# First pass and recurrent stages of a graph network in one block, and another order in attention

## The edit

The first pass moves into the block of the recurrent stages; its tensors become pieces of the stages' buffers (x rows in `run_marks`, sides in `n`, edges in `diff`, statistics in `rz`, PSUM banks in `gates`, `turn` and `aside`). A query is loaded once, to one partition, and spread to 100 partitions by a matmul with a selecting matrix. The moments of x are made in two parts (units 0 to 99 inside the pass, the rest behind it), with Newton steps on VectorE in place of ScalarE's root. The ranks are decoded at unit 6 of the first stage. In attention the projections of a tile start every 256 columns, so that one instruction reads three tiles, and z of the unit before is taken ahead of the next exponential.

```diff
+        pick_query = sb("pick_query", [JOIN_ROWS, RANK_TILES])
+                nc.gpsimd.affine_select(out=pick_query[:], in_=ones[0:JOIN_ROWS, 0:RANK_TILES], compare_op=ALU.is_equal, fill=0.0, base=-Q_ROW,
+                                        pattern=[[0, RANK_TILES]], channel_multiplier=1).then_inc(ident_set, 1)
...
-        with phase() as st:
-            x_rows = sb("x_rows", [P, X_RING, U * C // P], stack=st)
...
+            x_rows = run_marks[:].rearrange("p r e -> p (r e)").rearrange("p (s f) -> p s f", f=X_UNIT)
+            side = [piece(n, U * k, JOIN_ROWS, U) for k in range(ASK_RING)]
+            e_t = [piece(diff, U * k, C + 1, U) for k in range(E_RING)]
+            x_stats = piece(rz, 0, P, 6 * DENSE_UNITS * J).rearrange("p (t s) -> p t s", s=6)
+            asked = (turn, aside)
...
                 def load_query(v):
...
-                        sp.dma_start(query[slot][:], cols.partition_broadcast(RANK_TILES)).then_inc(q_loaded[slot], 16)
                         sp.dma_start(side[slot][Q_ROW:Q_ROW + 1, :], cols).then_inc(q_loaded[slot], 16)
...
+                def spread_query(v):
+                    if v < EDGE_UNITS:
+                        pe.wait_ge(q_loaded[v % ASK_RING], 16 * (v // ASK_RING + 1))
+                        wait(pe, sided, v - 1)
+                        nc.tensor.matmul(asked[v % 2][0:RANK_TILES, 0:U], pick_query[:], side[v % ASK_RING], start=True, stop=True).then_inc(q_spread, 1)
...
                 for v in range(EDGE_UNITS):
                     compare(v)
+                    spread_query(v + 2)
                     project(v)
                     if v:
                         add_up(v - 1)
...
+                pe.wait_ge(e_copied, EDGE_UNITS + 1)
+                pe.wait_ge(decoded, 1)
...
                 def take_sides(v):
                     if v < EDGE_UNITS:
-                        act.wait_ge(q_loaded[v % ASK_RING], 32 * (v // ASK_RING + 1))
-                        nc.scalar.activation(side[v % ASK_RING][0:RANK_TILES, :], query[v % ASK_RING][:], ACTF.Sign, bias=tile_bias[:]).then_inc(sided, 1)
+                        act.wait_ge(q_spread, v + 1)
+                        nc.scalar.activation(side[v % ASK_RING][0:RANK_TILES, :], asked[v % 2][0:RANK_TILES, 0:U], ACTF.Sign, bias=tile_bias[:]).then_inc(sided, 1)
...
-                act.wait_ge(x_step, MOMENT_STEPS)
-                nc.scalar.activation(x_moment[:, DELTA], x_moment[:, VAR], ACTF.Sqrt).then_inc(x_rooted, 1)
...
+                def row_moments(first, last, done):
+                    dve.wait_ge(x_seen, last)
+                    s, m = x_stats[:, first * J:last * J], x_moment[:, :, first * J:last * J]
+                    stats_to_moments(dve, s, m, x_step, done)
+                    dve.wait_ge(x_step, done + MOMENT_STEPS)
+                    invert_root(dve, m, x_step, done + MOMENT_STEPS)
+                    dve.wait_ge(x_step, done + X_STEPS)
...
                 for u in range(DENSE_UNITS):
...
+                    if u == X_SPLIT - 1:
+                        row_moments(0, X_SPLIT, 0)
...
                 for k in range(NORM_AHEAD):
                     norm_unit(all1, 0, k)
+                ranks_out()
+                row_moments(X_SPLIT, DENSE_UNITS, X_STEPS)
+                for u in range((DENSE_UNITS - 1 - STATS_LAG) // STATS_EVERY + 1, EDGE_UNITS):
+                    source_stats(dve, u)
...
                         if s is all1 and isinstance(i, int):
+                            if u == DECODE_AT:
+                                decode_ranks()
                             edge_moments_at(u)
...
-                        last = nc.tensor.matmul(projs[u % 2][:, j // 2, KV * (j % 2):KV * (j % 2 + 1)], hs_t[u % 2][:, P * j:P * (j + 1)], w_kv_sb[:],
+                        last = nc.tensor.matmul(projs[u % 2][:, j // 2, KV_STEP * (j % 2):KV_STEP * (j % 2) + KV], hs_t[u % 2][:, P * j:P * (j + 1)], w_kv_sb[:],
...
                 for u in range(EDGE_UNITS):
+                    if u:
+                        z_of(u - 1)
                     if u + 1 < EDGE_UNITS:
                         weigh(u + 1)
-                    if u:
-                        z_of(u - 1)
...
-                    for b, tiles in enumerate(TILES_OF_BANK):
-                        nc.vector.tensor_tensor(kq[u % 2][:, tiles], of_bank(u, b, 0), queries[:, tiles], ALU.mult).then_inc(kq_done, 1)
+                    nc.vector.tensor_tensor(kq[u % 2][:], keys_or_values(u, 0), q_all[:, u * J:(u + 1) * J, :], ALU.mult).then_inc(kq_done, 1)
...
-                    for b, tiles in enumerate(TILES_OF_BANK):
...
-                    last.then_inc(msg_ready, 1)
+                    nc.vector.tensor_tensor(mine[:, :, 0:C].rearrange("p j (h d) -> p j h d", h=HEADS),
+                                            keys_or_values(u, C).rearrange("p j (h d) -> p j h d", h=HEADS), weights, ALU.mult).then_inc(msg_ready, 1)
```

More of the change, by code:

```diff
@@ L163, in build @@
         edge_stats = sb("edge_stats", [P, 2 * E_TILES, 6])
-        until_att, until_all1 = ExitStack(), ExitStack()
+        until_att = ExitStack()
+        tile_step = sb("tile_step", [JOIN_ROWS, RANK_COLS + 1])
+        tile_bias = sb("tile_bias", [RANK_TILES, 1])
+        unit_column = sb("unit_column", [RANK_COLS + 1, 2 * EDGE_UNITS - 1])
         x_moment = sb("x_moment", [P, 5, DENSE_UNITS * J], stack=until_att)
-        tile_step = sb("tile_step", [JOIN_ROWS, RANK_COLS + 1], stack=until_all1)
-        tile_bias = sb("tile_bias", [RANK_TILES, 1], stack=until_all1)
-        unit_column = sb("unit_column", [RANK_COLS + 1, 2 * EDGE_UNITS - 1], stack=until_all1)
         src_got = [sem(f"src_got{k}") for k in range(RING)]
@@ L209, in build @@
             b_ih_at = sb("b_ih_at", [C + 1, G3], stack=st)
-            dst_next = sb("dst_next", [P, E_TILES], I32, stack=st)
+            dst_idx, dst_next = (sb(what, [P, E_TILES], I32, stack=st) for what in ("dst_idx", "dst_next"))
             runs_on = sb("runs_on", [P, E_TILES], stack=st)
@@ L582, in build @@
-        until_all1.close()
         class Stage:
@@ L685, in gather_x1 @@
                                              ).then_inc(x1_tile_got[u % RING], 16)
+        ASK_RING, E_RING, X_RING = 8, 4, 16
+        STATS_EVERY, STATS_LAG = 4, 12
+        E_SLOTS = [len(range(k, EDGE_UNITS, E_RING)) for k in range(E_RING)]
+        ASK_EVERY = 4
+        X_SPLIT, X_STEPS, DECODE_AT = 100, MOMENT_STEPS + 12, 6
         with phase() as st:
@@ L694, in build @@
             rows_a, rows_b, rz, n, diff = ring("rows_a"), ring("rows_b"), ring("rz", 2 * C), ring("n"), ring("diff")
-            run_marks = sb("run_marks", [C, R, U], stack=st)
+            run_marks = sb("run_marks", [P, R, U], stack=st)
             h_t, agg_t = ([sb(f"{what}{k}", [C + 1, U], stack=st) for k in range(2)] for what in ("h_t", "agg_t"))
@@ L704, in build, with flat, piece @@
                                      "blended", "summed", "carried", "normed_act", "normed_dve", "ones_ready", "bias_set", "n_and_x", "e_step"))
+            def flat(buf):
+                return buf[:].rearrange("p r j c -> p (r j c)")
+            def piece(buf, first, rows, cols):
+                return flat(buf)[0:rows, first:first + cols]
+            X_UNIT = U * C // P
+            x_rows = run_marks[:].rearrange("p r e -> p (r e)").rearrange("p (s f) -> p s f", f=X_UNIT)
+            side = [piece(n, U * k, JOIN_ROWS, U) for k in range(ASK_RING)]
+            e_t = [piece(diff, U * k, C + 1, U) for k in range(E_RING)]
+            e_out = [piece(diff, U * E_RING + J * C * k, P, J * C) for k in range(E_RING)]
+            x_stats = piece(rz, 0, P, 6 * DENSE_UNITS * J).rearrange("p (t s) -> p t s", s=6)
+            order = [piece(rz, 6 * DENSE_UNITS * J + U * k, RANK_COLS + 1, U) for k in range(2)]
+            counts = piece(rz, 6 * DENSE_UNITS * J + 2 * U, EDGE_UNITS, U)
+            spare = edge_moment[:].rearrange("p m t -> p (m t)")
+            found, low, mid, high, place, column = (spare[:, E_TILES * k:E_TILES * (k + 1)].bitcast(I32) for k in range(6))
+            rows_found, is_dst = (spare[:, E_TILES * k:E_TILES * (k + 1)] for k in (6, 7))
+            apart, count = [gates[0][:, k, :] for k in range(2)], gates[0][:, 2, :]
+            e_ps, turned_counts = [gates[1][:, k, :] for k in range(2)], gates[1][:, 2, :]
+            asked = (turn, aside)
+            x_loaded = [sem(f"x_loaded{k}", st) for k in range(0, X_RING, 2)]
+            x_seen, x_step = (sem(what, st) for what in ("x_seen", "x_step"))
+            q_loaded = [sem(f"q_loaded{k}", st) for k in range(ASK_RING)]
+            side_ones, q_spread, sided, parted, ordered, counted, decoded, counts_out, counts_turned = (
+                sem(what, st) for what in ("side_ones", "q_spread", "sided", "parted", "ordered", "counted", "decoded", "counts_out", "counts_turned"))
+            e_loaded = [sem(f"e_loaded{k}", st) for k in range(E_RING)]
+            e_stored = [sem(f"e_stored{k}", st) for k in range(E_RING)]
```

(181 more changed lines are left out.)

174 lines of the change are left out of this document (1 added, 173 removed).

## The computation

```python
h = relu(layernorm(x))
for i in range(3):                                # L0: gated graph layers
    m = h @ weight[i]
    agg = segment_sum(m[src], dst, 50000)
    gi = agg @ w_ih.T + b_ih;  gh = h @ w_hh.T + b_hh
    r = sigmoid(i_r + h_r);  z = sigmoid(i_z + h_z);  n = tanh(i_n + r * h_n)
    h = (1 - z) * n + z * h
x = x + h
h = relu(layernorm(x))
# L1: attention over the edges, 8 heads of 12 channels
score = exp(clip((K(h)[src] * Q(h)[dst] / sqrt(12) * E(edge_attr)).sum(-1), -5, 5))
wV = segment_sum(V(h)[src] * score, dst);  Z = segment_sum(score, dst)
x = x + wV / (Z + 1e-6)
```

## Where the time went without the edit

| | before |
|---|---|
| median of 3 runs | 1581.63 us (1580.16 to 1584.31) |
| profiled execution | 1589.7 us, span 1588.0 us |
| TensorE matmul busy | 1380.0 us (87%) |
| VectorE busy | 1338.5 us (84%) |
| ScalarE busy | 921.5 us (58%) |
| GpSimd busy | 736.6 us (46%) |

### One profiled run, no edit

How to read it: one execution, slowest core, us unless ns; L and a number is a source line. 1 busy time by engine, 2 the same in 40 slices (tenths; PEclk the granted TensorE clock), 3 DMA queues, 4 the chain that set the end, 5 groups by cost and what they waited for, 6 DMA issues and landing times. The chain is left out here.

```text
span 1588.0 us, 26452 instructions
## 1 busy us (share of the span) xinstructions
PE 1380.0 (87%) x6450; PEld 1039.7 (65%) x6450; DVE 1338.5 (84%) x3198; ACT 921.5 (58%) x1996; POOL 736.6 (46%) x735
## 2 busy tenths in 40 slices
PE   3988699999899999999999999999989954855763
PEld 1444477776677777777777777777767743844652
DVE  4778699999878799999978798989978868868884
ACT  1222599999888767777733376666643322743441
POOL 6776177775200047740000038777720006777665
PEclk9865799999999999999999999999999985566776
DMA  6997499999722266664543389999994315631220
GB/s 183 312 304 236 122 250 260 257 255 251 192 59 83 78 183 201 202 188 163 182 132 123 117 260 320 327 327 323 327 263 121 105 53 133 179 85 50 69 61 24
DMA packets 158760, 292.34 MB, mean 184 GB/s; under 512 B 26635, under 2 KB 51463, under 8 KB 158669
## 3 DMA queue, kind: packets, MB, share of 16 engines
q1 hardware_dynamic: 111187, 214.16, 40.6%
q0 software_dynamic: 38016, 66.89, 21.2%
q10 hardware_dynamic: 9466, 10.27, 2.2%
HBM read 171.18 MB, written 121.02 MB: 184 GB/s over the span
## 5 line engine op out<-in xcount | busy, mean ns | idle before, releaser
L875 PE MATMUL gates<-w_h,h_t 97*128 97x288 f32 x2952 | 841.7, 410 | 8.3 <-DVE n L1039 7.0
L875 PEld LDWEIGHTS gates<-w_h,h_t 97*128 97x128 f32 x2952 | 523.0, 190 | 126.6 <-DVE n L1039 17.5
L941 ACT ACTIVATE rz<-gates 128x576 f32<-128x576 f32 x492 | 317.6, 645 | 290.3 <-PE gates L879 176.6
L184 POOL DMA_INDIRECT src_h<-h_table,src_row x198 | 215.4, 1088 | 402.4 <-issue 402.1
L1039 DVE TENSOR_TENSOR n<-gates,rz 128x288 f32<-128x288 f32 x492 | 222.6, 453 | 114.2 <-ACT rz L941 89.7
L889 ACT ACTIVATE h_t<-turn 96x384 f32<-96x384 f32 x492 | 234.5, 477 | 9.5 <-PE turn L844 9.3
L896 ACT ACTIVATE n<-n 128x576 f32<-128x576 f32 (+1 forms) x249 | 168.1, 675 | 49.9 <-DVE n L1054 47.0
L879 PE MATMUL gates<-w_f,agg_t 97*128 97x288 f32 x594 | 193.7, 408 | 0.0
L844 PE MATMUL turn<-ident,rows_a 128*96 128x128 f32 x1083 | 178.8, 273 | 14.6 <-issue 13.1
L1074 DVE TENSOR_TENSOR diff<-rz,diff 128x576 f32<-128x576 f32 (+1 forms) x249 | 184.5, 741 | 0.0
L844 PEld LDWEIGHTS turn<-ident,rows_a 128*96 128x96 f32 x1083 | 126.3, 126 | 87.0 <-issue 37.9
(11 more groups left out here) (170 smaller groups left out, 1675.3 us busy)
## 6 DMA issues: line engine op xcount, KB each, us to landing
h_table<-n SPq DMA_DIRECT2D x162, 288.0 KB, 3.0
rows_a<-h_table SPq DMA_DIRECT2D x162, 288.0 KB
x_rows<-in_x SPq DMA_DIRECT2D x65, 288.0 KB
rows_a<-in_x SPq DMA_DIRECT2D x65, 288.0 KB
h_table<-diff POOLq DMA_DIRECT2D x65, 288.0 KB, 5.9
rows_b<-in_x SPq DMA_DIRECT2D x65, 288.0 KB
out<-n SPq DMA_DIRECT2D x65, 288.0 KB, 7.1
out<-diff POOLq DMA_DIRECT2D x65, 288.0 KB, 7.3
```

Source lines behind the costliest of these rows:

```text
L184: nc.gpsimd.indirect_dma_start(dest[:, t], None, table, bass.IndirectOffsetOnAxis(ap=idx[:, t:t + 1], axis=0)).then_inc(done, 16)
L875: last = nc.tensor.matmul(gates[par][:, j, 0:G3], h_t[par][:, P * j:P * (j + 1)], w_h[:], start=True, stop=True)
L941: nc.scalar.activation(rz[:, s.slot(k)], gates[(s.first + k) % 2][:, :, C:G3], ACTF.Sigmoid).then_inc(rz_ready, 1)
```

## A guess before measuring

It took DMA to bound the first pass's start, TensorE its end, and GpSimd the changed attention. Terms 5 + 12 - 5 + 8 = 20 us off 1582 gave 1562 us, range 1543 to 1592.

## Timing with the edit

New time over old: 0.9838, so faster.

The changed kernel takes 1558.23 us (median of 4 runs, 1552.68 to 1563.55) against 1582.97 us (1580.16 to 1586.41): a ratio of 0.9838, 95% interval 0.9816 to 0.9860, or 24.7 us less.

A forecast was written before the change was run, and what follows sets the result against it.

The forecast's parts named there:

- 5 us from the first pass: First pass: dropping the query broadcast gains 17 us, the added TensorE matmul cancels this down to 5 us gained.
- 7 us from the joining of the pass with the stages: Between first pass and stages: 12 us gained, about 5 us of it given back.
- 8 us from attention: Attention: earlier z saves 0.36 us a unit, 12 us less something at the ends, so 8 us.
- priced it by its bytes: First pass: query broadcast of 153.6 KB a unit at 302 GB/s is 0.5 us, 17 us over 33 units.
- a matmul that TensorE would be too slow for: First pass: one more 384-column matmul a unit; TensorE has room at full clock, none at half clock.
- 46 us in the worst case: First pass, other side: TensorE stays at half clock, 1.4 us more a unit, 1613 us in all; slower given 0.15.
- DMA bounding only the start of the pass and TensorE the end: First pass: DMA busy throughout 20:60 at 302 GB/s; TensorE busy 18.93 of 20 us at the end.
- The gap between the pass and the stages: From VectorE's last clipping of ranks to the first gates product: 25 us before, 13 us estimated, 12 us gained.
- What was to be given back: About 5 us lost again to decoding in a full VectorE and to Newton steps in the first pass.
- GpSimd then sets the pace at 3 x 1.28 us: Attention: with z earlier VectorE needs under 3.8 us a unit, so GpSimd's scatters set 3.84 us, from 4.2.
- the count of units that gain: Attention: 0.36 us a unit counted to 12 us, less only something at the ends, leaving 8 us.

## Afterwards

### Why the prediction was right, and which terms were not

The time fell within the range given, 24.7 us where 20 were forecast, but two of the three terms behind the sum were wrong, in opposite directions. Forecast were 5 us from the first pass, 7 us from the joining of the pass with the stages (12 less 5 given back), and 8 us from attention. Measured, taking the parts out one by one, were 13 to 20 us, 7.5 us, and 0 to 5 us. That the sum came so near is in part luck.

The main cause is the broadcast load that went out of the first pass. The prediction priced it by its bytes, 153.6 KB at 302 GB/s, 0.5 us a unit of edges and 17 us in all, and took 12 us of that off again for a matmul that TensorE would be too slow for, which left 5 us. That step failed. With the load put back beside the matmul, and read by nobody, the kernel took 1573.5 us in place of 1558.2; with the load put back in place of the matmul it took 1571.6. With the attention of before, the step from load to matmul was worth 19.5 us (1576.7 to 1557.2). The pass then needs 4.0 us a unit at 302 GB/s, as before the change, and without the load 2.9 us at 339 GB/s; VectorE, which waited 29.1 us for x rows before, no longer waits for any. So the load costs at least 1.1 us a unit, over twice its share of the bytes.

Two parts of the difference can be read. GpSimd's gathers go at a pace of their own, 33 in 40 us in either kernel, and move 1.6 MB of the 12.0 MB that went in those 40 us before. The units themselves get only the rest, 260 GB/s by this estimate, at which the load is 0.6 us and not 0.5. And the shape of the load counts. Sent to 96 partitions in place of 100, the rate was 325 GB/s, the pass ended 3.6 us sooner of the 18.9 us that the load had cost it, and the time was 1568.9 us, in a range that overlaps. The Trainium skill (DMA: Bandwidth & Descriptors, section "Why a DMA increments its semaphore by 16 and not by 1") says that a load to 100 partitions is carried by 10 of the 16 engines and one to 96 by all. The traces agree: their queue has about 10 four-byte packets for each load to 100 partitions and 16 for each to 96, read as one for each engine. But with all 16 engines most of the cost is still there, so the number of engines accounts for a fifth of it at most. Why the load lowers the whole rate beyond this stays open.

The matmul in its place was feared to cost 1.4 us a unit at half clock, and 46 us in the worst case. This rested on DMA bounding only the start of the pass and TensorE the end; the DMA engines were full up to 140 us (share 1.03), and the pass ends at 155. Beside the load the matmul cost nothing: with it the pass ended 1.3 us earlier than without. Without the load it could not be taken away, since the copies are needed; there TensorE's work with the matmul, 2.89 us a unit, is no more than 0.04 us above what VectorE needs by itself (2.85). TensorE, busy for all of 40 us between 60 and 100 us, was granted the full 2.4 GHz (1.00) there, where the mean was 0.66 before, between the levels of 1.2 and 2.4 GHz, with pauses between its matmuls. The Trainium skill (TensorE: Matmul & The Clock Gate, section "What's actually happening") says that activity releases the throttle, and this trace agrees. But the clock was not the reason for the gain: with the load back, the mean clock was 0.83 with the matmul and 0.67 without it, and the pass ended within 1.3 us of the same time. Nor is there room left: with the spreading matmul issued twice the period rose from 2.89 to 3.53 us and the pass ended 10.8 us later (1565.5 us in all, in an interval that overlaps).

The gap between the pass and the stages was forecast to shrink from 25 to 13 us, and shrank to 14.2. That mechanism was right. With this joining alone, the broadcast and the old attention kept, the kernel took 1576.7 us against 1584.2: 7.5 us less, and the lead of 10.2 us at the first product of the gates was still 12.0 us at the end of the stages. What was to be given back was mis-sized: 5 us was allowed, for decoding the ranks in the first stage and for the Newton steps in the pass (VectorE's arithmetic in place of ScalarE's root). The Newton part alone made one step of the pass 11.98 us long in place of 2.89, so by the trace it cost 9.1 us, because the pass without the load is one that VectorE fills; with the load, rows piled up meanwhile and the time was made good. That part was not run by itself. The decoding cost about a microsecond by the traces: the lead over the kernel before is 28.7 us at the first product of the first stage and 27.8 us at that of the second (410.49 against 438.25). With the joining alone nothing was lost there (10.2 and 10.3 us).

Attention was to give 8 us. That z, the sum by which attention divides, no longer makes VectorE wait, and that GpSimd then sets the pace at 3 x 1.28 us, was right: three scatters take 3.85 us in place of 4.21. From the last product of the stages to the last scatter it takes 281.7 us in the kernel before and 273.9 in the changed one, near the 8 us forecast. But with the old attention in the otherwise changed kernel it takes 278.9, so the new attention is worth 5 us there. The step that failed is the count of units that gain. Where scatters start with a backlog, units run at GpSimd's own 3.86 us with the old attention too: the first 7 did in the kernel before, and the first 14 in the run with the old attention put back, where VectorE's additions were up to 17.9 us ahead. Why the backlog is longer there is not known. In the medians the part is worth 5.0 us with the broadcast in place (1576.7 to 1571.6, ranges that overlap) and cannot be seen without it (1557.2 with the old attention, 1558.2 with the new), where single runs lie up to 14 us apart. What makes the runs differ so is not known.

### What to carry to other kernels

In a pass that waits for data, a broadcast load should be priced by how the pace of the whole pass changes with it, not by its bytes alone. Where TensorE has idle time in such a pass, as here, a selecting matmul on one loaded row can be the cheaper way to spread it. Before work is moved into a stage because an engine idles there, ask whether the same change takes away what it idled for: VectorE's slack in the first pass was wait for data, and went with the load. And where a queue of scatters ends last, a faster producer gains only the units in which the queue had run empty.

### What the runs showed of the hardware

With the DMA engines full (share 1.01 to 1.07), the rate between 60 and 100 us was 298 to 307 GB/s in the four traces with loads broadcast to 100 partitions, 325 GB/s with 96, and 339 GB/s in the changed kernel, which has none. With the spreading matmul issued twice, where TensorE and not the loads set the pace, the share still read 0.94 at 293 GB/s, so a share near 1 does not by itself show that loads are the limit. In GpSimd's row of scatters the gap ahead of a scatter was 0.30 us where the data had long been there, and 0.66 us at the first tile of a unit where VectorE had finished it 0.1 us before GpSimd was through with the last.
